# Moving the weighing, the relus and the gathers, with sample 0's last layer in plain fp32 products

## The edit

Six things change together. VectorE weighs sample 1's outputs too, out of three banks instead of two and the helper's. The turn from the experts to the queries is in another order, with fewer waits and warming products. A gather is issued in two halves, behind the third and the fourth scores of the next unit, and the last one head by head; sample 1's last two units gather into bank 4, and ScalarE unfolds behind the exps. The relus of sample 1's hidden values are all ScalarE's. The sum of sample 0's powers is folded once more. And sample 0's second product of the last layer multiplies the plain square in fp32, which leaves out its rounded square and its rest.

```diff
...
 T_AT = {step: n + 1 for n, step in enumerate([step for steps in TERNARY.values() for step in steps] + list(TERNARY_LATE.values()))}
-OUT_BANK = (4, 5)
+OUT_BANK = (4, 5, 6)
 SHARED_AFTER = 4
-HELPED = tuple(range(4, NE - 1))
 FIRST_ONLY = 3
-HELPED_BANK = 6
 ADDS = []
-for _expert in range(SH, NE):
-    ADDS += [(_expert, b) for b in range(1 if _expert in HELPED else B)]
+for _expert in range(SH, NE - FIRST_ONLY):
+    ADDS += [(_expert, b) for b in range(B)]
     if _expert == SHARED_AFTER:
         ADDS += [("shared", b) for b in range(B)]
-ADDS.insert(len(ADDS) - 1, ("helped", 1))
+ADDS += [(_expert, b) for b in range(B) for _expert in range(NE - FIRST_ONLY, NE)]
 SUM_BANK = 2
+LAST_BANK = 4
 MAX_BANK = (4, 5, 6)
...
 LEAD = 9
-SCALED_AT = (1, 2, 6, 7)
+SCALED_AT = (1, 2, 5, 6)
 PERM = (0, 2, 1, 3)
...
 QUERIES_KEPT = (1, 2, 3)
-WARM_BANK = 5
+WARM_BANK = 3
 QUERIES_BEFORE = {8: 4}
...
-def out_bank(j):
-
-    return 7 if j < SH or j == NE - 1 else OUT_BANK[j % 2]
+def out_bank(j, b=0):
+
+    if j >= NE - FIRST_ONLY and b:
+        j -= 1
+    return 7 if j < SH or j == NE - 1 else OUT_BANK[(j - SH) % 3]
...
-            def add_scaled(n):
-
-                pool.wait_ge(out_scaled, n + 1)
-                if n == 0:
-                    ins = nc.gpsimd.tensor_copy(x_helped[:, :], scaled_out[:, 0, :])
-                else:
-                    pool.wait_ge(helped, n)
-                    ins = nc.gpsimd.tensor_tensor(x_helped[:, :], x_helped[:, :], scaled_out[:, n % 2, :], ALU.add)
-                ins.then_inc(helped, 1)
-
             def scale_ternary(n):
...
             mask_values(1, slice(0, L))
-            pool.wait_ge(att_added, 1 + FOLD_PIECES)
-
-            def hidden_rest(n):
-                pool.wait_ge(h_high, n + 1)
-                pool.wait_ge(h_ok, n + 1)
-                nc.gpsimd.tensor_tensor(hs_low[:, blocks_at(n)], h_sq[:, blocks_at(n)], hs_high[:, blocks_at(n)].bitcast(F32), ALU.subtract).then_inc(h_low0, 1)
-
-            for n in range(N0):
-                hidden_rest(n)
             pool.wait_ge(h2_ok, N0)
             nc.gpsimd.tensor_tensor(h_4[:, 0:HID // 2], h_4[:, 0:HID // 2], h_4[:, HID // 2:HID], ALU.add).then_inc(h4_added, 1)
+            pool.wait_ge(h4_added, 1)
+            nc.gpsimd.tensor_tensor(h_4[:, 0:HID // 4], h_4[:, 0:HID // 4], h_4[:, HID // 4:HID // 2], ALU.add).then_inc(h4_added, 1)
             pool.wait_ge(powers_ok, 1)
...
             weights_high(3 + WS - 1)
-            def scale_outputs(j):
-
-                n = HELPED.index(j)
-                act.wait_ge(used, j + 1)
-                act.wait_ge(route, ROUTE_STEPS)
-                if n >= 2:
-                    act.wait_ge(helped, n - 1)
-                nc.scalar.activation(scaled_out[:, n % 2, :], bank[:, HELPED_BANK, 0:L], ACT.Copy,
-                                     scale=cw[:, 1, CT + expert(j):CT + expert(j) + 1]).then_inc(out_scaled, 1)
-
             for j in range(SH, NE):
...
                     norm_root(act, 2, 0)
-                if j - 1 in HELPED:
-                    scale_outputs(j - 1)
                 if j + 2 < NE:
...
+            def unfold(b):
+
+                act.wait_ge(gathered2, TILES * b + 2)
+                act.wait_ge(half_ok, 2)
+                for n in (1, 2, 3):
+                    act.wait_ge(q_ok[n], 1)
+                nc.scalar.activation(swap_in[:, b, :], bank[:, SUM_BANK, 0:L], ACT.Identity, scale=half1[:, :]).then_inc(att_step, 1)
+                nc.scalar.activation(val[:, b, :], bank[:, SUM_BANK, 0:L], ACT.Identity, scale=half0[:, :]).then_inc(att_step, 1)
+
             shift(0)
...
                     shift(g // GROUPS + 1)
-                u = g // GROUPS
-                if g % GROUPS == 3 and u % TILES == 2:
-                    b = u // TILES
-                    act.wait_ge(gathered2, u)
-                    act.wait_ge(half_ok, 2)
-                    for n in (1, 3):
-                        act.wait_ge(q_ok[n], 1)
-                    act.wait_ge(q_ok[2], 1)
-                    nc.scalar.activation(swap_in[:, b, :], bank[:, SUM_BANK, 0:L], ACT.Identity, scale=half1[:, :]).then_inc(att_step, 1)
-                    nc.scalar.activation(val[:, b, :], bank[:, SUM_BANK, 0:L], ACT.Identity, scale=half0[:, :]).then_inc(att_step, 1)
+                if g == 3 * GROUPS - 1:
+                    unfold(0)
                 if g == H + 3:
...
+            unfold(1)
             split_high(0)
             nc.scalar.copy(x_kept[:, :, :], turned_at(7, 0)).then_inc(x4_kept, 1)
+            act.wait_ge(gathered2, NU)
+            act.wait_ge(folded, FOLDED + FOLD_PIECES)
+            nc.scalar.activation(last_val[:, :], sums_last, ACT.Identity, scale=half1[:, :]).then_inc(att_step, 1)
             act.wait_ge(table_ok, 5)
             nc.scalar.activation(table[:, :], epsc[:, :], ACT.Sqrt, bias=epsc[:, :]).then_inc(table_ok, 1)
-            act.wait_ge(gathered2, NU)
-            act.wait_ge(folded, FOLDED + FOLD_PIECES)
-            nc.scalar.activation(last_val[:, :], bank[:, SUM_BANK, L:2 * L], ACT.Identity, scale=half1[:, :]).then_inc(att_step, 1)
             relu(0)
-            square(0, h_high, hs_high)
             square(0, h_ok, h_sq)
             relu(1)
-            square(1, h_high, hs_high)
             norm_root(act, 3, 1)
             square(1, h_ok, h_sq)
+            split_high(1)
             power(0)
-            split_high(1)
-            power(1)
-            relu_piece(0)
-            relu_piece(1)
-            round_high(0)
-            round_high(1)
+            for n in range(HP):
+                relu_piece(n)
+            for n in range(HP):
+                round_high(n)
             sum_half(0)
-            round_high(2)
-            round_high(3)
             mean_power(0)
...
                     hidden(j + 2)
-                weigh(j, range(1 if j in HELPED or j == NE - 1 else B))
+                weigh(j, range(1 if j >= NE - FIRST_ONLY else B))
                 if j == SHARED_AFTER:
...
-            dve.wait_ge(weighed, ADDS.index((NE - 1, 0)) + 1)
+            weighed_before(dve, NE - 1, 0)
             norm_stats(2, 0)
...
             centre(0)
+            weigh(NE - 3, (1,))
             spread_out(0)
-            add_helped()
-            weigh(NE - 1, range(1, B))
-            dve.wait_ge(weighed, ADDS.index((NE - 1, 1)) + 1)
+            weigh(NE - 2, (1,))
+            weigh(NE - 1, (1,))
+            weighed_before(dve, NE - 1, 1)
             norm_stats(2, 1)
...
-            def piece_relu(n):
-                dve.wait_ge(half_done, n // 2 + 1)
-                psum = bank[:, HALF_BANK[n // 2], 2 * P * (n % 2):2 * P * (n % 2) + 2 * P]
-                nc.vector.tensor_scalar(r_out[:, 2 * P * n:2 * P * n + 2 * P], psum, 0.0, None, ALU.max).then_inc(piece_relu_ok, 1)
+            def power(n):
+                dve.wait_ge(h_ok, n + 1)
+                nc.vector.tensor_tensor(h_4[:, blocks_at(n)], h_sq[:, blocks_at(n)], h_sq[:, blocks_at(n)], ALU.mult).then_inc(h2_ok, 1)
             def piece_square(n):
-                if n < 2:
-                    dve.wait_ge(half_relu_ok, n + 1)
-                else:
-                    dve.wait_ge(piece_relu_ok, n - 1)
+                dve.wait_ge(half_relu_ok, n + 1)
                 c = slice(2 * P * n, 2 * P * n + 2 * P)
...
                     pe.wait_ge(lg_ok, 1)
-                if j >= SH + 2:
-                    outputs_read(pe, "shared" if out_bank(j) == 7 else j - 2)
+                if j >= NE - FIRST_ONLY and 1 in samples:
+                    if j == NE - FIRST_ONLY:
+                        outputs_read(pe, j - 1)
+                    else:
+                        weighed_before(pe, j - 1, 0)
+                elif j >= SH + len(OUT_BANK):
+                    outputs_read(pe, "shared" if out_bank(j) == 7 else j - len(OUT_BANK))
+                if j == SH + 2:
+                    pe.wait_ge(cfull_ok, 1)
                 if j == NE - 1:
                     pe.wait_ge(t_meant, 8)
-                if j in HELPED[1:] and 1 in samples:
-                    pe.wait_ge(out_scaled, HELPED.index(j))
-                if j == NE - 1 and 1 in samples:
-                    pe.wait_ge(weighed, ADDS.index((NE - 1, 0)) + 1)
                 for b in samples:
-                    o = bank[:, out_bank(j), L * b:L * b + L]
-                    if b and j in HELPED:
-                        o = bank[:, HELPED_BANK, 0:L]
+                    o = bank[:, out_bank(j, b), L * b:L * b + L]
                     mm = nc.tensor.matmul(o, y[:, j % 3, P * b:P * b + P], w_raw[:, j % WR, WU:WE],
-                                          start=(j != 1 and (b == 0 or j in HELPED)), stop=(j >= SH), skip_group_check=True)
+                                          start=(j != 1 and (b == 0 or j >= NE - FIRST_ONLY)), stop=(j >= SH), skip_group_check=True)
                 mm.then_inc(used if 1 in samples else used_first, 1)
...
-            for n in (0, 1, 3, 4):
```

(116 more changed lines are left out.)

## The program it belongs to

```python
x = x + long_conv_attention(ctx, ctx, layernorm(x), ssm_kernel, D, head_dim=8)      # x (16, 128, 256) fp32
x = x + experts(layernorm(x), ...)                                                  # 16 routed (top 2) and 2 shared
x = x + attention(layernorm(x), ctx, mask, Wq, bq, Wk, bk, Wv, bv)                  # 16 heads of 8 channels
x = x + ternary_ffn(layernorm(x), W_fc, W_proj)

def experts(x, ...):
    aff = sigmoid(x @ wa); topk_p, topk_i = top_k(aff, 2); topk_p /= sum(topk_p)
    # every expert on every token, then combined by its weight
    y = (gelu(x @ g + gb) * (x @ w1 + b1)) @ w2 + b2
    return x + shared + sum(y * combine)

def ternary_ffn(x, W_fc, W_proj):       # 256 -> 1024 -> 256
    h = square(relu(x @ ternary(W_fc).T))
    hn = h * rsqrt(mean(square(h), axis=-1) + eps)
    return hn @ ternary(W_proj).T
```

## Where the time went without the edit

| what | value |
|---|---|
| time before, median of 3 runs | 143.78 us (143.33 to 143.99) |
| the profiled execution | 143.67 us |
| its span, slowest of 8 cores | 142.0 us (139.5 to 142.0) |
| PE busy | 128.5 us (90%) |
| DVE busy | 97.2 us (68%) |
| ACT busy | 96.7 us (68%) |
| POOL busy | 77.1 us (54%) |
| granted TensorE clock, all cores | 0.998 to 1.000 |
| chain that ended last, PE's share | 65% |

### Profiler output for the unedited kernel

The page is one execution under the profiler, slowest core; times in us unless marked ns, Lnnn a source line. Parts: engine busy times, 40 slices in busy tenths (PEclk is TensorE's granted clock), DMA queues, the critical chain, the costliest instruction groups (busy, mean ns, idle before and its releaser), DMA issues.

```text
span 142.0 us, 3627 instructions; the slowest of 8 cores (139.5 to 142.0 us)
## 1 busy us (share of the span) xinstructions
PE 128.5 (90%) x983; PEld 102.1 (72%) x986; DVE 97.2 (68%) x214; ACT 96.7 (68%) x190; POOL 77.1 (54%) x99
## 2 busy tenths in 40 slices
PE   5995999997999999989989978998999998796992
PEld 3683765753979889879879946867787865484891
DVE  5099883864563558877588786879699797176383
ACT  5513484969697979678675652965668687879470
POOL 6069959604548948876885522277701375264500
PEclk9999999999999999999999999999999999999999
DMA  2999999478006334568501500000000000000002
GB/s 42 246 251 337 320 306 207 149 235 355 9 5 215 107 120 129 205 180 213 202 3 40 112 0 2 0 5 0 0 2 5 0 5 2 0 0 2 5 2 74
DMA packets 5620, 14.54 MB, mean 102 GB/s; under 512 B 844, under 2 KB 1118, under 8 KB 5345
## 3 DMA queue, kind: packets, MB, share of 16 engines
q1 hardware_dynamic: 5457, 14.04, 33.2%
q10 hardware_dynamic: 144, 0.26, 0.7%
HBM read 12.99 MB, written 0.26 MB: 93 GB/s over the span
## 4 chain that ended last, share of the span: by engine, by line
PE 65%; issue 9%; DMA 8%; DVE 7%; ACT 7%; POOL 1%; ACTq 1%; DVEq 0%; POOLq 0%; SPq 0%
PE bank L1320 14%; PE bank L1364 10%; PE bank L1460 6%; PE bank L1512 6%; PE bank L1493 5%; DMA ctx_t<-in_ctx_t 4%; PE bank L1210 4%; DMA w_raw<-in_experts 4%; PE bank L1573 3%; PE bank L1208 2%; PE bank L1243 2%; PE bank L1442 2%; DVE front L353 2%; ACT scaled_out L699 2%; PE bank L1476 1%
## 5 line engine op out<-in xcount | busy, mean ns | idle before, releaser
L495 POOL TENSOR_TENSOR w_low<-w_raw,w_high 128x512 fp32r<-128x512 f32 x18 | 24.0, 1342 | 6.1 <-ACT w_high L603 5.9
L1320 PE MATMUL bank<-x_high,w_high 128*128 128x256 f32 x72 | 23.1, 321 | 0.0
L756 ACT ACTIVATE work<-bank 128x512 f32<-128x512 f32 x32 | 17.4, 605 | 8.3 <-PE bank L1493 7.9
L1091 DVE TENSOR_REDUCE mx<-bank 128x2 f32<-128x512 f32 x32 | 20.0, 683 | 3.4 <-PE bank L1460 3.4
L1364 PE MATMUL bank<-w_raw,y 128*128 128x256 f32 x72 | 18.8, 385 | 1.9 <-ACT scaled_out L699 1.8
L1320 PE MATMUL bank<-x_high,w_low 128*128 128x256 f32 x72 | 20.3, 282 | 0.0
L1320 PE MATMUL bank<-x_low,w_high 128*128 128x256 f32 x72 | 20.3, 282 | 0.0
L1364 PEld LDWEIGHTS bank<-w_raw,y 128*128 128x128 f32 x72 | 12.2, 189 | 4.3 <-issue 3.2
L1320 PEld LDWEIGHTS bank<-x_high,w_high 128*128 128x128 f32 x72 | 13.7, 190 | 2.3 <-issue 1.2
L1460 PE MATMUL bank<-kz,w_low 128*128 128x256 f32 x64 | 13.4, 301 | 1.4 <-DVE w_low L1070 0.6
L526 POOL TENSOR_TENSOR x_helped<-x_helped,scaled_out 128x256 f32<-128x256 f32 x12 | 9.9, 823 | 8.6 <-ACT scaled_out L699 8.5
(11 more groups left out here) (218 smaller groups left out, 306.2 us busy)
## 6 DMA issues: line engine op xcount, KB each, us to landing
w_raw<-in_experts SPq DMA_DIRECT2D x18, 384.0 KB, 4.3
front<-in_toeplitz SPq DMA_DIRECT2D x8, 256.0 KB, 7.7
front<-in_w_fc SPq DMA_DIRECT2D x1, 1024.0 KB, 6.3
front<-in_w_proj SPq DMA_DIRECT2D x1, 1024.0 KB, 9.5
kz<-work SPq DMA_DIRECT2D x8, 128.0 KB, 3.0
wqkv<-in_wqkv_t SPq DMA_DIRECT2D x1, 576.0 KB, 9.6
x_all<-in_x ACTq DMA_DIRECT2D x1, 256.0 KB, 5.9
ctx_t<-in_ctx_t SPq DMA_DIRECT2D x1, 256.0 KB, 5.7
```

Of the source, the lines that this page charges most:

```text
L495: nc.gpsimd.tensor_tensor(w_low[:, s, :], w_raw[:, j % WR, 0:WU], w_high[:, s, :].bitcast(F32), ALU.subtract).then_inc(w_low_ok, 1)
L756: nc.scalar.activation(probs[:, g % (2 * RING), :], bank[:, SCORE_BANK[g % 3], :], ACT.Exp).then_inc(probed, 1)
L1091: nc.vector.tensor_reduce(mx[:, g // GROUPS, :, g % GROUPS], bank[:, MAX_BANK[g % 3], :].rearrange("p (k s) -> p k s", k=KB), AX_X, ALU.ma ...
L1320: mm = nc.tensor.matmul(o, w[:, j % WS, c], xs[:, k, :], start=(k == 0 and n == 0), stop=(k == KB - 1 and n == 2))
```

## Measured

The edit cost 1.8% of the run time.

The changed kernel takes 145.95 us (median of 4 runs, 145.59 to 147.71) against 143.83 us of the kernel before in the same session: 2.1 us more. The ratio estimated from the individual runs is 1.0178, interval 1.0091 to 1.0265, which is 2.6 us. The whole interval lies above 1, so the changed kernel is slower; whether by as much as 2% stays open. In some executions, whatever the kernel, the cores of one die show a lower clock and the time is some per cent longer; ratios and counts of clock values leave these out. The profiled execution took 146.24 us, its slowest core's span is 144.3 us.

The account below looks back on a forecast made before the run. TensorE was taken to pace the kernel from the gating to the end; -1.0 + 1.0 + 0.4 + 0.4 = +0.8 over 143.8 us. Forecast 144.5 us, range 142.4 to 146.0, with chance 0.50 for slower.

Parts of the forecast that it names:

- Experts and turn: Experts' loop and turn to the queries: removing the helper chain saves 0.3 us and 0.7 us, together -1.0 us.
- The 0.7 us for the turn: Turn from experts to queries: with the helper's waits gone, 0.7 us less.
- Halved gathers: Attention: each halving pays a slower first pair (0.43 instead of 0.24 us) again, in about five places: +1.0 us.
- Last gather head by head: End of attention: neighbouring products share a column group and slow down, mostly hidden by the unfolding wait that goes: +0.4 us.
- The whole attention: Attention: halved gathers at +1.0 us and the last gather head by head at +0.4 us.
- Last layer: Last layer: slower plain products mostly replace warming and waits; four ScalarE relus and a later power sum: net +0.4 us.

Follow-up runs that it names:

- the run with the 2.7 us wait: The changed kernel with stretched warming products, plus sample 0's last layer as rounded square and rest again, without the old warming products there: 145.18 us, ratio 1.0142.

## Afterwards

### Why the prediction missed

The prediction had the direction, slower, and the wrong cause and size: 0.8 us (its sum gives 144.6 us, its forecast says 144.5) where 2.1 us was measured by medians and 2.6 us by the ratio. That 145.95 us still lies inside its range of 142.4 to 146.0 us is luck: a cost that it did not have makes up for gains and losses that it mis-sized.

**The main cause of the outcome is TensorE's clock between the experts and the attention, a term that the sum did not have.** The changed order issues two pairs of warming products at once and then leaves TensorE 1.3 us without an instruction. On six of eight cores the granted clock then goes from 2.4 to 1.2 GHz for 3.4 or 7 us, during the query products and first maxima. That costs 1.6 or 3.2 us on the core that has it, and in all four runs the slowest core was one with a mean clock of 0.976 or less. With this wait filled by seven spread pairs, and nothing else changed, the kernel takes 143.10 us instead of 145.95, level with the kernel before (ratio 0.9997 in place of 1.0178). The opposite test agrees: the kernel before without its warming products takes 144.61 us against 143.32, and its clock falls in the same place. The prediction treated the warming products as filling that could be dropped: its sum took 0.7 us off the turn for the removed waits and nothing for what they had kept up.

**Experts and turn: -1.0 forecast, -1.6 measured at full clock.** The forecast took 0.3 us off the experts' loop and 0.7 us off the turn to the queries, for the helper chain over ScalarE and GpSimd that goes. The waits of the helper did go, and that was worth more than forecast, but all of it came inside the experts. They fell from 49.14 to 46.72 us: 1.1 us at their end, where TensorE had waited 0.8 us for ScalarE's scaled outputs, and 1.3 us inside the loop, mostly in two steps of 3.07 us that became 2.51. VectorE took up the eleven extra weighings there without holding TensorE. The 0.7 us for the turn is a step that failed: it went from 1.72 to 2.18 us, and the way from the first query product to the first scores from 7.37 to 7.71 us. What the first query product waits for is not the helper's sum of sample 1 but VectorE's normalised sample 0, so leaving the experts earlier opened a wait of 1.33 us.

**Halved gathers: +1.0 forecast, 0.0 measured.** The forecast was one more slow pair of products for each halved gather, in the units in which TensorE never waits. The step itself is there: 3.69 us a unit against 3.47, and 0.43 us instead of 0.24 us for the pair behind each half. In the sum it is not: first scores to last gather takes 30.58 us before and after, and with each gather issued whole again, the wait in the turn filled, the kernel takes 143.02 us against 143.10 with halves. In the units before the last gather TensorE waits for ScalarE's exps when gathers are whole, and there the halves earn what they cost earlier (2.78 and 2.48 us for two units, against 3.35 and 2.81). The step that failed was to add up a cost in one half of a stage without following it to the stage's end.

**Last gather head by head: +0.4 forecast, 0.0 measured.** Forecast were four times 0.43 us for three heads (1.7 us) and twice for the fourth; measured are 1.0 us for the three and 0.98 us for the fourth. So neighbouring heads overlap better than forecast, and one head alone pays its two products in full. The whole attention, forecast at +1.4, came out level. The page "TensorE: Matmul & The Clock Gate" of the Trainium skill (section "Why this matters for your kernels") has products with outputs in distinct column groups run at the same time. The trace agrees, with 16 records in 1.00 us when the groups alternate against 4 in 0.98 us in one group.

**Last layer: +0.4 forecast, +1.4 measured.** Up to the last product it takes 15.20 us against 14.48, and the result ends 1.28 us behind that product against 0.59. The reasons given were a later power sum and the four relus of sample 1, all ScalarE's now, and both show in the trace; it is the size of this term that was off. ScalarE waits 1.22 us for the power sum before its last square, and this square (0.72 us), the root (0.30 us) and the inverse (0.17 us) now end the kernel. Ahead of that TensorE waits twice, 0.60 and 0.46 us, for sample 1's squares behind those relus, where it did not wait before. The plain products are not to blame: with the clock held, a rounded square and its rest in the same new order make the kernel slower (144.41 us, 1.0048 of before, against 0.9997). Which part of that order, the relus, the place of the turned pieces or that of the power sum, costs how much was not tried; the waits only point at the first and the last.

At full clock these add up to -0.2 us from the first expert product to the result. So without the clock's fall the change ends level, as the run with the filled wait shows, not at the +0.8 us of the forecast.

### What to carry to other kernels

Warming products, and what keeps them spread over a wait, belong in the sum like any other work: before a change takes them out or bunches them, read the granted clock of the stretches behind that wait, on every core, since the slowest of eight sets the time. A reordering that saves a microsecond can lose more where it opens an idle one of TensorE ahead of a long run of products: here 1.3 us idle cost 1.6 or 3.2 us. And follow a cost through its stage: one that is paid where TensorE is bound can be earned back where it waits.

### What the hardware showed that was not expected

- After one idle piece of 1.3 us the clock fell on six cores and not on the other two: in the changed kernel cores 4 and 5 had the same wait as core 3 and kept 2.4 GHz. After three pieces of 0.5 to 0.8 us close together it fell on three of eight, and a wait of 2.7 us took it from all eight, with 32 of 32 mean clocks at 0.990 or below over four runs.
- The fall can come after the wait as well as in it. In the changed kernel it always came after: on core 3 the clock was still full when the products started again at 84.5 us, and at half from about 86.3 us on, while TensorE was busy. In the kernel before without its warming products, and on seven cores of the run with the 2.7 us wait, it fell while TensorE was still waiting. In the changed kernel it lasted about 3.4 or 7 us.
- Three heads of a gather, both products of each head in turn, took 1.0 us; the fourth head's two products alone took 0.98 us.
